# Latent attention: own semaphores for each head's slot of q, reloaded six units ahead, and k in four slots

## Chip, cores and metric

The kernel runs on one core of a Trainium2 chip. The metric is the time of one execution on the device, in microseconds (us). The core's engines are TensorE (PE in the profile; PEld is its loading of weights), VectorE (DVE), ScalarE (ACT), GpSimd (POOL) and SyncE (SP), which issues most of the DMAs. Each engine runs its own instructions in order, and semaphores order the engines among one another.

## What is computed

Two transformer layers on x of 8 x 512 x 128. The change touches only the attention of the second layer, which has 16 heads of 8 elements and gets its keys and values through a latent of 32 elements:

```python
xn = _layernorm(x)
q = (xn @ Wq + bq).reshape(B, S, 16, 8)
latent = xn @ Wl + bl
k = (latent @ Wk + bk).reshape(B, S, 16, 8)
v = (latent @ Wv + bv).reshape(B, S, 16, 8)
scores = jnp.einsum('bihd,bjhd->bhij', q, k) * 8 ** -0.5
attn = jax.nn.softmax(scores, axis=-1)
out = jnp.einsum('bhij,bjhd->bihd', attn, v).reshape(B, S, 128)
out = out @ Wo + bo
```

The rest (layer norms, the first layer's attention with position embeddings, the two mixtures of experts) is the same before and after.

## The kernel before

The program is a chain of phases with a barrier between two. The norm phase of the second layer also projects q and k, splits each into a high and a low part and stores both in DRAM (`latent_q`, `latent_k`). The phase after it, `latent_attention_phase`, is the one that changes.

It works in units. A unit `m` is one head of one batch: 8 x 16 = 128 units. Four heads (`HG = 4`) make a group `it`, so there are 32 groups, four to a batch. All four heads of a group share one tile of k (`k_parts[:, r]`, three blocks of 32 rows: high, low, high), and each head `u` has a slot of q (`q_parts[:, r, u]`) whose rows outside the head are zero, so that one matmul over 96 rows gives high x high, high x low and low x high. `r = it % 2`: there are two sets of slots. Loads of a set all count on one semaphore, `parts_loaded[r]`: three for k and three for each of the four heads.

A unit goes through two passes of scores. First `scores` (L1874): four matmuls of 128 queries by 512 keys (c = 0 to 3) into two banks, and VectorE takes the negated maximum of each row (L1802). SyncE copies the maxima to row 96 of that head's slot of q (`load_maxima`, L1741), where they stand against a row of ones in k. Then `scores_by_keys` (L1883): four matmuls with keys and queries exchanged, which have the maxima subtracted by that row, and ScalarE takes the exponential (L1848). `weigh` (L1896) multiplies the values with it; `sums` (L1903) and `output` (L1913) follow once a group, and the bias row (L1911) once a batch.

TensorE's order is written out in `step`: in step n it interleaves `scores_by_keys` of unit n and `scores` of unit n + 2, chunk by chunk, with the weighing after c = 1, the sums after c = 2 of the third step of a group and the output projection after c = 2 of the fourth. The inner batches run in a hardware loop (`Fori`).

SyncE's order is one list: k and q of groups 0 and 1 first; then for each unit its maxima row, and behind the maxima of a group's second unit (`m % HG == 1`) the k of the next group and the q of its first head, and behind those of the third unit the q of the other three heads. The waits of `load_k` see to it that the set of slots is free.

GpSimd fills `k_parts` with the row of ones in the norm phase (L1545) and, in the attention phase, issues scattered stores of tokens for the experts beside its share of the attention.

Of the kernel before, what the change touches and what calls it, by code (L numbers as in the profile page):

```python
# [17 lines left out]
F32R = mybir.dt.float32r  # L18
# [4 lines left out]
P = 128  # L23
# [1414 lines left out]
class Latent:  # L1438
# [9 lines left out]
    def __init__(self, nc, ctx, d):  # L1448
        def sb(name, shape, dt=F32):
            return ctx.enter_context(nc.sbuf_tensor("la_" + name, shape, dt))  # L1450

        HG, TB = self.HG, d.TB
        self.q_rows, self.k_rows = (nc.dram_tensor(f"latent_{n}", (d.B, 2, P, d.S), F32, kind="Internal").ap()
                                    for n in ("q", "k"))
        self.v = sb("v", [P, d.T])
        self.wo = sb("wo", [P, d.HEADS1 // HG, P])
        self.k_parts = sb("k_parts", [P, 2, d.S], F32R)
        self.vh = sb("vh", [P, HG, TB, 32])
        self.ones_row = sb("ones_row", [P, 1])
        self.bo_row = sb("bo_row", [1, TB, P])  # L1460
        self.sum_rows = sb("sum_rows", [P, P])
        self.counted = {n: nc.alloc_semaphore(name="la_" + n) for n in (
            "zeroed", "parts0", "parts1", "vh_ready", "scores_done", "max_done", "max_rows0", "max_rows1", "max_rows2", "max_rows3", "turned", "exp_done",
            "weighed", "out_kept", "sum_done", "inv_ready", "aT_ready", "y_done", "y_added")}


def latent_programs(nc, ctx, core, d, la, Wl, bl, Wv, bo, Wq, bq, Wk, Wo, turned, score_ps, xnT_done, score_out, xn_done):
# [58 lines left out]
    def on_pool(pool):  # L1526
# [18 lines left out]
        pool.tensor_copy(la.k_parts[:], la.ones_row[:].unsqueeze(2).to_broadcast([P, 2, S])).then_inc(set_up, 1)  # L1545
# [107 lines left out]
def latent_attention_phase(nc, core, d, plan, la):  # L1653
# [6 lines left out]
    with ExitStack() as ctx:  # L1660
# [22 lines left out]
        parts_loaded = sem("parts0"), sem("parts1")  # L1683
        PARTS_LOADED = 3 * (HG + 1) * 16
# [29 lines left out]
        with nc.Block() as block:  # L1714

            @block.sync
            def _(sp):
# [3 lines left out]
                def load_k(it):  # L1721
                    b, g, r = it // GROUPS, it % GROUPS, it % 2
                    sp.wait_ge(zeroed, 2 * min(it, 1) + 3)
                    if it >= 2:
                        sp.wait_ge(turned, TB * HG * (it - 1) + 1)
                    rows = slice(g * F, (g + 1) * F)
                    for t, part in enumerate((0, 1, 0)):
                        sp.dma_start(k_words[t * F:(t + 1) * F, r, :], la.k_rows[b, part, rows]).then_inc(parts_loaded[r], 16)

                def load_q(it, heads):  # L1730
                    b, g, r = it // GROUPS, it % GROUPS, it % 2
                    for u in heads:
                        head = slice((g * HG + u) * DH, (g * HG + u + 1) * DH)
                        for t, part in enumerate((0, 0, 1)):
                            at = t * F + u * DH
                            sp.dma_start(q_words[at:at + DH, r, u, :], la.q_rows[b, part, head]).then_inc(parts_loaded[r], 16)
# [7 lines left out]
                for it in range(2):  # L1744
                    load_k(it)
                    load_q(it, range(HG))
                for m in range(UNITS):
                    load_maxima(m)
                    it = m // HG + 1
                    if 2 <= it < ITS:  # L1750
                        if m % HG == 1:
                            load_k(it)
                            load_q(it, (0,))
                        if m % HG == 2:
                            load_q(it, range(1, HG))
# [111 lines left out]
            def _(pe):  # L1867
                def scores(m, b, g, u, c):
                    r = g % 2
                    if c == 0 and u == 0:  # L1870
                        pe.wait_ge(parts_loaded[r], PARTS_LOADED * (b * (GROUPS // 2) + g // 2 + 1) + 1)
                    if c >= 2 or exists(m - 1):
                        pe.wait_ge(max_done, TB * m + c)
                    pe.matmul(scores_ps[:, c % 2, :], q_parts[0:MAX, r, u, c::TB], k_parts[0:MAX, r, :],  # L1874
                              start=True, stop=True).then_inc(scores_done, 1)

                def scores_by_keys(m, b, g, u, c):
# [5 lines left out]
                    pe.matmul(turned_ps[:, c % 2, :], k_parts[:, r, c * P:(c + 1) * P], q_parts[:, r, u, :],  # L1883
# [980 lines left out]
```

## Time and profile before

| | us |
|---|---|
| median of 3 runs | 3247.21 |
| the runs | 3244.58, 3248.99, 3247.21 |
| the profiled execution's own time | 3245.29 |
| its span, first to last instruction | 3243.6 |
| mean granted clock of TensorE | 0.917 |

The span is what the profile shows from the first to the last instruction of the one profiled execution; that execution's own time is 1.7 us longer, and the median of the runs 1.9 us above that. The latent attention lies from 2317 to 2950 us of the span. The granted clock is a share of the full 2.4 GHz, with 0.5 as the lower level (1.2 GHz).

### The profile page before, as it was taken

Reading aid. Unit: us, or ns where it says so; the run is one execution under the profiler, and the core shown is the slowest. Engines: PE = TensorE matmul, PEld = TensorE weight load, DVE = VectorE, ACT = ScalarE, POOL = GpSimd, SP = SyncE. Lnnn points to the kernel's source line nnn. Section 1 sums busy time; section 2 is a strip of 40 time slices with the busy share of each in tenths; the row PEclk is TensorE's granted clock in tenths of the full one; section 3 lists DMA queues with packets and bytes.
Section 4 is the critical chain, followed back from the end, with each engine's and each line's share of the span. In section 5 each row is a group of like instructions: output and inputs, shape, how many; then the busy total and the mean of one; then the engine's idle time right before and its main releaser. Section 6 shows DMA issues by size and latency. Waiting matters only on the chain. (4 is left out here: it accounts for less than half of the span.)

```text
span 3243.6 us, 48005 instructions
## 1 busy us (share of the span) xinstructions
PE 2653.6 (82%) x12387; PEld 1623.8 (50%) x12388; DVE 2579.8 (80%) x3168; ACT 1972.1 (61%) x3945; POOL 1461.4 (45%) x1329
## 2 busy tenths in 40 slices
PE   4688888888888888888888758874698999898997
PEld 3354444454445444444454436653344444445984
DVE  5799999999999999999999925566676677674556
ACT  2588888777778888877877734432354454443321
POOL 2455555555555555555555510062223323231176
PEclk9899998999998989999999879995799999998999
DMA  6000000000000000000000022134211111112552
GB/s 251 17 25 24 24 24 24 24 22 20 23 24 24 24 24 24 24 24 23 20 23 23 22 60 79 49 84 142 76 35 35 34 33 33 33 36 66 159 158 69
DMA packets 214178, 157.15 MB, mean 48 GB/s; under 512 B 45916, under 2 KB 187986, under 8 KB 212690
## 3 DMA queue, kind: packets, MB, share of 16 engines
q1 hardware_dynamic: 201810, 131.05, 13.2%
q0 software_dynamic: 12288, 25.19, 2.7%
q8 instruction: 31, 0.51, 0.1%
q14 instruction: 49, 0.40, 0.0%
HBM read 80.37 MB, written 58.72 MB: 43 GB/s over the span
## 5 line engine op out<-in xcount | busy, mean ns | idle before, releaser
L1153 DVE COPY_PREDICATED cw_table_ps<-cw_masks,cw_table_ps 128x1024 f32<-128x1024 int16 (+5 forms) x384 | 540.7, 1408 | 51.1 <-DVE cw_table_ps L1153 0.7
L1353 PE MATMUL cw_scores_ps<-cw_kT,cw_qT 128*128 128x512 f32 x1024 | 557.5, 672 | 25.0 <-ACT cw_kT L1220 17.3
L1848 ACT ACTIVATE la_probsT<-la_turned_ps 128x512 f32<-128x512 f32 x512 | 294.7, 598 | 330.6 <-PE la_turned_ps L1883 321.6
L1802 DVE TENSOR_REDUCE la_neg_max<-la_scores_ps 128x1 fp32r<-128x512 f32 x512 | 331.9, 678 | 188.2 <-PE la_scores_ps L1874 177.4
L1372 PE MATMUL cw_turn_ps<-ident,cw_probs 128*128 128x128 f32 x2048 | 317.4, 305 | 178.5 <-ACT cw_probs L1280 113.0
L1234 ACT COPY cw_logits<-cw_scores_ps 128x1024 f32<-128x1024 f32 x256 | 259.2, 1012 | 295.3 <-PE cw_scores_ps L1353 295.3
L1372 PEld LDWEIGHTS cw_turn_ps<-ident,cw_probs 128*128 128x128 f32 x2048 | 253.4, 155 | 319.7 <-issue 161.8
L1280 ACT ACTIVATE cw_probs<-cw_logits,cw_neg_max 128x512 f32<-128x512 f32 x512 | 364.0, 727 | 11.5 <-DVE cw_neg_max L1160 7.6
L1060 POOL CAST cw_shift_f<-cw_shift 128x1280 bf16<-128x1280 int16 x64 | 80.1, 1252 | 589.3 <-DVE cw_masks L1137 589.3
L1874 PE MATMUL la_scores_ps<-la_k_parts,la_q_parts 96*128 96x512 f32 x512 | 244.4, 479 | 69.7 <-DMA la_q_parts<-latent_q 68.8
L1353 PEld LDWEIGHTS cw_scores_ps<-cw_kT,cw_qT 128*128 128x128 f32 x1024 | 201.1, 217 | 191.5 <-issue 155.6
L1160 DVE TENSOR_REDUCE cw_neg_max<-cw_logits 128x4 f32<-128x2048 f32 x128 | 290.3, 2269 | 0.0
L1228 ACT COPY cw_probsT<-cw_turn_ps 128x512 f32<-128x512 f32 x512 | 275.3, 594 | 3.5 <-PE cw_turn_ps L1372 3.4
L1883 PE MATMUL la_turned_ps<-la_q_parts,la_k_parts 128*128 128x512 f32 x512 | 253.9, 496 | 4.2 <-DMA la_q_parts<-la_neg_max 0.8
L1384 PE MATMUL cw_out_ps<-cw_probsT,cw_v 128*64 128x512 f32 x1024 | 251.2, 612 | 5.3 <-ACT cw_probsT L1228 5.3
L1083 POOL TENSOR_TENSOR cw_frac<-cw_frac,cw_slope 128x1280 f32<-128x1280 f32 x64 | 185.8, 2903 | 89.3 <-ACT cw_slope L1262 89.3
L1874 PEld LDWEIGHTS la_scores_ps<-la_k_parts,la_q_parts 96*128 96x128 f32 x512 | 159.3, 311 | 118.3 <-issue 60.9
L1124 DVE TENSOR_TENSOR_SCAN cw_lead<-cw_g_sig,cw_cap 128x1368 f32<-128x1368 f32 x64 | 191.9, 2999 | 28.2 <-ACT cw_g_sig L1246 28.2
L1766 POOL COPY la_vh<-la_v 128x32 f32<-128x32 f32 x128 | 26.9, 210 | 402.5 <-PE la_out_ps L1896 311.1
L1171 DVE TENSOR_TENSOR_SCAN cw_table_ps<-cw_keep,cw_table_ps 128x1368 f32<-128x1368 bf16 x64 | 192.7, 3011 | 2.2
L1088 POOL TENSOR_TENSOR cw_logits<-cw_logits,cw_frac 128x1280 f32<-128x1280 f32 x64 | 185.5, 2899 | 13.4 <-POOL cw_frac L1083 13.4
L2551 POOL DMA_INDIRECT ex_got<-expert_y,plan_slots x128 | 123.3, 963 | 146.5 <-DMA expert_y<-ex_y_out 108.1
(241 smaller groups left out, 5443.6 us busy)
## 6 DMA issues: line engine op xcount, KB each, us to landing
cw_x_batch<-xn_T SPq DMA_DIRECT2D x64, 256.0 KB, 2.4
expert_x<-attn_out SPq DMA_DIRECT2D x6, 2048.0 KB, 26.6
ex_x_in<-expert_x SPq DMA_DIRECT2D x48, 256.0 KB, 3.1
expert_y<-ex_y_out SPq DMA_DIRECT2D x48, 256.0 KB, 2.2
cw_wout<-Wout_dram SPq DMA_DIRECT2D x256, 32.0 KB
la_k_parts<-latent_k SPq DMA_DIRECT2D x96, 64.0 KB
la_q_parts<-latent_q SPq DMA_DIRECT2D x384, 16.0 KB
expert_x<-attn_out SPq DMA_DIRECT2D x5, 1024.0 KB, 10.3
```

Of the source, the lines that this page charges most:

```text
L1153: dve.copy_predicated(rows[:, :, far + 1:H1][:, :, ::-1], masks[:, i, :, far + 1:H1][:, :, ::-1], rows[:, :, 1:H1 - far][:, :, ::-1]).then ...
L1160: dve.tensor_reduce(neg_max[:, h], logits[:, k, h * TB:(h + 1) * TB], AX.X, ALU.max, negate=True).then_inc(max_ready, 1)
L1228: act.copy(probsT[:, c, :], turn_ps[:, c % 2, :]).then_inc(probs_ready, 1)
L1234: act.copy(logits[:, k, b:R:TB, :], scores_ps[:]).then_inc(logits_ready, 1)
L1280: act.activation(probs[:, h, b].rearrange("p c k -> p (c k)"), logits[:, k, h * TB + b, :], ACT.Exp, bias=neg_max[:, h, b:b + 1], accum_ou ...
L1353: op = pe.matmul(scores_ps[:, h, :], qT[:, k, b * P:(b + 1) * P], kT[:, h], start=True, stop=True)
L1372: op = pe.transpose(turn_ps[:, c % 2, b * P:(b + 1) * P], probs[:, h, b, c], core.ident[:])
L1384: pe.matmul(out_ps[half, :], v[:, c, h * DH:(h + 1) * DH], probsT[:, c, :], start=(c < 2), stop=(c >= TB - 2)).then_inc(out_done, 1)
L1802: dve.tensor_reduce(neg_max[:, u, c:c + 1], scores_ps[:, c % 2, :], AX.X, ALU.max, negate=True).then_inc(max_done, 1)
L1848: act.activation(probsT[:, u, c, :], turned_ps[:, c % 2, :], ACT.Exp).then_inc(exp_done, 1)
L1874: pe.matmul(scores_ps[:, c % 2, :], q_parts[0:MAX, r, u, c::TB], k_parts[0:MAX, r, :], start=True, stop=True).then_inc(scores_done, 1)
L1883: pe.matmul(turned_ps[:, c % 2, :], k_parts[:, r, c * P:(c + 1) * P], q_parts[:, r, u, :], start=True, stop=True).then_inc(turned, 1)
```

## The change

Each head's slot of q gets a semaphore of its own (eight), and each of now four slots of k as well (four), in place of the two of before. The k of group `it` goes to slot `g = it % 4`. The q of unit m + 6 is loaded behind the maxima of unit m, after a wait until the slot's former unit, m - 2, has its turned scores; the k of a group is loaded two groups ahead. At the start, k and q of group 0, k of group 1 and then the first maxima row are issued; q of units 4 to 6 follows. TensorE waits for k at a group's first unit and for q at each unit.

```diff
                                     for n in ("q", "k"))
         self.v = sb("v", [P, d.T])
         self.wo = sb("wo", [P, d.HEADS1 // HG, P])
-        self.k_parts = sb("k_parts", [P, 2, d.S], F32R)
+        self.k_parts = sb("k_parts", [P, d.HEADS1 // HG, d.S], F32R)
         self.vh = sb("vh", [P, HG, TB, 32])
         self.ones_row = sb("ones_row", [P, 1])
         self.bo_row = sb("bo_row", [1, TB, P])
         self.sum_rows = sb("sum_rows", [P, P])
         self.counted = {n: nc.alloc_semaphore(name="la_" + n) for n in (
-            "zeroed", "parts0", "parts1", "vh_ready", "scores_done", "max_done", "max_rows0", "max_rows1", "max_rows2", "max_rows3", "turned", "exp_done",
+            "zeroed", "k_loaded0", "k_loaded1", "k_loaded2", "k_loaded3", "q0_loaded0", "q0_loaded1", "q0_loaded2", "q0_loaded3",
+            "q1_loaded0", "q1_loaded1", "q1_loaded2", "q1_loaded3", "vh_ready", "scores_done", "max_done", "max_rows0", "max_rows1", "max_rows2", "max_rows3", "turned", "exp_done",
             "weighed", "out_kept", "sum_done", "inv_ready", "aT_ready", "y_done", "y_added")}
 
 
@@ -1542,7 +1543,7 @@
         pool.affine_select(out=la.ones_row[:], in_=la.ones_row[:], compare_op=ALU.is_equal, fill=0.0, base=-3 * F,
                            pattern=[[0, 1]], channel_multiplier=1).then_inc(set_up, 1)
         pool.wait_ge(set_up, 3)
-        pool.tensor_copy(la.k_parts[:], la.ones_row[:].unsqueeze(2).to_broadcast([P, 2, S])).then_inc(set_up, 1)
+        pool.tensor_copy(la.k_parts[:], la.ones_row[:].unsqueeze(2).to_broadcast([P, d.HEADS1 // HG, S])).then_inc(set_up, 1)
         made = 4
         for out in range(4):
             cols = la.sum_rows[:, 32 * out:32 * out + 32].rearrange("p (h j) -> p h j", h=2)
@@ -1680,8 +1681,9 @@
         y_ps = ps("y_ps", [P, S])
         out_ps = ps("out_ps", [P, S])
 
-        parts_loaded = sem("parts0"), sem("parts1")
-        PARTS_LOADED = 3 * (HG + 1) * 16
+        k_loaded = [sem(f"k_loaded{g}") for g in range(GROUPS)]
+        q_loaded = [[sem(f"q{r}_loaded{u}") for u in range(HG)] for r in range(2)]
+        LOADED = 3 * 16
         F = HG * DH
         MAX = 3 * F
         zeroed = sem("zeroed")
@@ -1719,21 +1721,22 @@
                 maxima_words = neg_max.bitcast(F32)
 
                 def load_k(it):
-                    b, g, r = it // GROUPS, it % GROUPS, it % 2
-                    sp.wait_ge(zeroed, 2 * min(it, 1) + 3)
-                    if it >= 2:
-                        sp.wait_ge(turned, TB * HG * (it - 1) + 1)
+                    b, g = it // GROUPS, it % GROUPS
+                    if b >= 1:
+                        sp.wait_ge(turned, TB * HG * (it - GROUPS + 1) + 1)
                     rows = slice(g * F, (g + 1) * F)
                     for t, part in enumerate((0, 1, 0)):
-                        sp.dma_start(k_words[t * F:(t + 1) * F, r, :], la.k_rows[b, part, rows]).then_inc(parts_loaded[r], 16)
-
-                def load_q(it, heads):
+                        sp.dma_start(k_words[t * F:(t + 1) * F, g, :], la.k_rows[b, part, rows]).then_inc(k_loaded[g], 16)
+
+                def load_q(m):
+                    it, u = m // HG, m % HG
                     b, g, r = it // GROUPS, it % GROUPS, it % 2
-                    for u in heads:
-                        head = slice((g * HG + u) * DH, (g * HG + u + 1) * DH)
-                        for t, part in enumerate((0, 0, 1)):
-                            at = t * F + u * DH
-                            sp.dma_start(q_words[at:at + DH, r, u, :], la.q_rows[b, part, head]).then_inc(parts_loaded[r], 16)
+                    if it >= 2:
+                        sp.wait_ge(turned, TB * (m - 2 * HG + 1) + 1)
+                    head = slice(m % d.HEADS1 * DH, (m % d.HEADS1 + 1) * DH)
+                    for t, part in enumerate((0, 0, 1)):
+                        at = t * F + u * DH
+                        sp.dma_start(q_words[at:at + DH, r, u, :], la.q_rows[b, part, head]).then_inc(q_loaded[r][u], 16)
 
                 def load_maxima(m):
                     r, u = m // HG % 2, m % HG
@@ -1741,18 +1744,19 @@
                     sp.dma_start(q_words[MAX:MAX + 1, r, u, :].rearrange("o (p b) -> o p b", b=TB), maxima_words[:, u, :]
                                  ).then_inc(max_rows[u], 16)
 
-                for it in range(2):
-                    load_k(it)
-                    load_q(it, range(HG))
+                sp.wait_ge(zeroed, 3)
+                load_k(0)
+                for m in range(HG):
+                    load_q(m)
+                sp.wait_ge(zeroed, 5)
+                load_k(1)
                 for m in range(UNITS):
                     load_maxima(m)
-                    it = m // HG + 1
-                    if 2 <= it < ITS:
-                        if m % HG == 1:
-                            load_k(it)
-                            load_q(it, (0,))
-                        if m % HG == 2:
-                            load_q(it, range(1, HG))
+                    for n in range(HG, 7) if m == 0 else (m + 6,):
+                        if n < UNITS:
+                            load_q(n)
+                    if m % HG == 1 and m // HG + 2 < ITS:
+                        load_k(m // HG + 2)
 
             @block.gpsimd
             def _(pool):
@@ -1867,11 +1871,13 @@
             def _(pe):
                 def scores(m, b, g, u, c):
                     r = g % 2
-                    if c == 0 and u == 0:
-                        pe.wait_ge(parts_loaded[r], PARTS_LOADED * (b * (GROUPS // 2) + g // 2 + 1) + 1)
+                    if c == 0:
+                        if u == 0:
+                            pe.wait_ge(k_loaded[g], LOADED * (b + 1) + 1)
+                        pe.wait_ge(q_loaded[r][u], LOADED * (b * (GROUPS // 2) + g // 2 + 1) + 1)
                     if c >= 2 or exists(m - 1):
                         pe.wait_ge(max_done, TB * m + c)
-                    pe.matmul(scores_ps[:, c % 2, :], q_parts[0:MAX, r, u, c::TB], k_parts[0:MAX, r, :],
+                    pe.matmul(scores_ps[:, c % 2, :], q_parts[0:MAX, r, u, c::TB], k_parts[0:MAX, g, :],
                               start=True, stop=True).then_inc(scores_done, 1)
 
                 def scores_by_keys(m, b, g, u, c):
@@ -1880,7 +1886,7 @@
                         pe.wait_ge(max_rows[u], 16 * (b * GROUPS + g + 1) + 1)
                     if c >= 2 or exists(m - 1):
                         pe.wait_ge(exp_done, TB * m + c)
-                    pe.matmul(turned_ps[:, c % 2, :], k_parts[:, r, c * P:(c + 1) * P], q_parts[:, r, u, :],
+                    pe.matmul(turned_ps[:, c % 2, :], k_parts[:, g, c * P:(c + 1) * P], q_parts[:, r, u, :],
                               start=True, stop=True).then_inc(turned, 1)
 
                 def weigh(m, it, u, half):
```

SyncE's order follows from loops, so here are the rows that it comes to. In them, `la_k_parts<-latent_k` is a load of k (32 rows of 512), `la_q_parts<-latent_q` one of q (8 rows of 512, one head and block), and `la_q_parts<-la_neg_max` a maxima row; x3 means three in a row. First SyncE at the start of the phase and through the first groups, before the change:

```order
L1728 DMA la_k_parts<-latent_k 32x512 x3
L1736 DMA la_q_parts<-latent_q 8x512 x12
L1728 DMA la_k_parts<-latent_k 32x512 x3
L1736 DMA la_q_parts<-latent_q 8x512 x12
L1741 DMA la_q_parts<-la_neg_max 1x128x4 x6
L1728 DMA la_k_parts<-latent_k 32x512 x3
L1736 DMA la_q_parts<-latent_q 8x512 x3
L1741 DMA la_q_parts<-la_neg_max 1x128x4
L1736 DMA la_q_parts<-latent_q 8x512 x9
L1741 DMA la_q_parts<-la_neg_max 1x128x4 x3
```

Twelve q loads follow k twice before the first maxima row; then k and the first head's q of a group stand ahead of a maxima row, and the other nine behind it. The same place with the change:

```order
L1729 DMA la_k_parts<-latent_k 32x512 x3
L1739 DMA la_q_parts<-latent_q 8x512 x12
L1729 DMA la_k_parts<-latent_k 32x512 x3
L1744 DMA la_q_parts<-la_neg_max 1x128x4
L1739 DMA la_q_parts<-latent_q 8x512 x9
L1744 DMA la_q_parts<-la_neg_max 1x128x4
L1739 DMA la_q_parts<-latent_q 8x512 x3
L1729 DMA la_k_parts<-latent_k 32x512 x3
L1744 DMA la_q_parts<-la_neg_max 1x128x4
L1739 DMA la_q_parts<-latent_q 8x512 x3
L1744 DMA la_q_parts<-la_neg_max 1x128x4
L1739 DMA la_q_parts<-latent_q 8x512 x3
```

The second dozen of q has moved behind the first maxima row and has shrunk to nine; from there on each maxima row has three q loads behind it, and k follows those of every fourth.

## Rows read from the trace of the kernel before

**Rows 1.** The page: costliest groups; busy, mean ns, idle before and its releaser.

```profile
L1874 PE MATMUL la_scores_ps<-la_k_parts,la_q_parts 96*128 96x512 f32 x512 | 244.4, 479 | 69.7 <-DMA la_q_parts<-latent_q 68.8
```

**Rows 2.** Waits, 2350 to 2930 us: who waited for whom; us, times, longest.

```profile
PE la_scores_ps L1874 <- DMA la_q_parts<-latent_q: 56.9, 30, 2.5
```

**Rows 3.** SyncE's queue in order of time: start, us, engine, line, operation.

```profile
2740.42 1.46 SPq L1728 DMA_DIRECT2D la_k_parts<-latent_k  x3
2741.93 1.00 SPq L1736 DMA_DIRECT2D la_q_parts<-latent_q  x3
2743.51 0.47 SPq L1741 DMA_DIRECT2D la_q_parts<-la_neg_max  x1
2744.03 3.19 SPq L1736 DMA_DIRECT2D la_q_parts<-latent_q  x9
```

**Rows 4.** Timeline of TensorE, one group; idle before in brackets.

```profile
2741.76 0.40 PE L1874 MATMUL la_scores_ps<-la_k_parts,la_q_parts 96*128 96x512 f32 x1
...
2745.42 0.39 PE L1874 MATMUL la_scores_ps<-la_k_parts,la_q_parts 96*128 96x512 f32 x1
...
2748.67 0.62 PE L1874 MATMUL la_scores_ps<-la_k_parts,la_q_parts 96*128 96x512 f32 x1 [1.84 <-DMA la_q_parts<-latent_q]
...
2751.03 0.40 PE L1874 MATMUL la_scores_ps<-la_k_parts,la_q_parts 96*128 96x512 f32 x1
...
2755.42 0.40 PE L1874 MATMUL la_scores_ps<-la_k_parts,la_q_parts 96*128 96x512 f32 x1
...
2759.84 0.40 PE L1874 MATMUL la_scores_ps<-la_k_parts,la_q_parts 96*128 96x512 f32 x1
```

**Rows 5.** Timeline of VectorE in the same group.

```profile
2742.20 2.69 DVE L1802 TENSOR_REDUCE la_neg_max<-la_scores_ps 128x1 fp32r<-128x512 f32 x4
```

**Rows 6.** Stretches: length, busy time and count per engine, PEclk, DMA share, GB/s.

```profile
2347.62:2917.27 569.65, 511.06 (x2153) 270.38 (x2152) 397.04 (x585) 277.43 (x494) 173.26 (x261) 0.93 0.13 34
2603.23:2622.57 19.34, 17.43 (x77) 9.23 (x76) 14.00 (x22) 9.58 (x18) 7.07 (x11) 1.00 0.13 34
2720.70:2740.42 19.72, 17.80 (x75) 9.40 (x74) 13.66 (x21) 9.57 (x18) 6.01 (x10) 0.91 0.13 34
2740.42:2758.50 18.08, 16.16 (x75) 8.95 (x74) 13.65 (x21) 9.59 (x18) 6.00 (x10) 1.00 0.14 37
2425.77:2444.28 18.51, 16.16 (x75) 8.94 (x74) 13.65 (x20) 9.57 (x18) 6.15 (x10) 1.00 0.15 38
2552.80:2556.20 3.40, 3.40 (x12) 1.00 (x12) 1.38 (x2) 0.60 (x1) 1.77 (x2) 0.52 0.06 19
```

**Rows 7.** Timeline of TensorE at 2552 us.

```profile
2552.49 0.81 PE L1874 MATMUL la_scores_ps<-la_k_parts,la_q_parts 96*128 96x512 f32 x1 [1.97 <-DMA la_q_parts<-latent_q]
```

**Rows 8.** SyncE's queue at the start of the phase.

```profile
2320.68 4.04 SPq L1736 DMA_DIRECT2D la_q_parts<-latent_q  x12
...
2330.11 17.41 SPq L1741 DMA_DIRECT2D la_q_parts<-la_neg_max  x6
```

**Rows 9.** Timeline of TensorE at the start of the phase.

```profile
2326.09 1.24 PE L1874 MATMUL la_scores_ps<-la_k_parts,la_q_parts 96*128 96x512 f32 x2 [11.94 <-DMA la_q_parts<-latent_q]
```

**Rows 10.** Timeline of TensorE and its weight loads, 17th scores matmul.

```profile
2339.02 0.31 PEld L1874 LDWEIGHTS la_scores_ps<-la_k_parts,la_q_parts 96*128 96x128 f32 x1 [0.20 <-issue]
2339.06 0.58 PE L1874 MATMUL la_scores_ps<-la_k_parts,la_q_parts 96*128 96x512 f32 x1
```

**Rows 11.** Timeline of GpSimd in the norm phase.

```profile
2209.63 1.04 POOL L1545 CAST la_k_parts<-la_ones_row 128x1024 fp32r<-128x1024 f32 x1
...
2246.42 1.27 POOL L1563 TENSOR_TENSOR lat_q_lo<-lat_q_full,lat_q_hi 128x512 fp32r<-128x512 f32 x1 [32.69 <-ACT lat_q_full L1621]
```

**Rows 12.** One line's instructions, L1741, the maxima rows: time from issue to landing.

```profile
DMA to landing us min/median/max: 1.9/1.9/3.6
```

**Rows 13.** SyncE's queue in the first groups.

```profile
2347.62 2.26 SPq L1728 DMA_DIRECT2D la_k_parts<-latent_k  x3
```

**Rows 14.** Timeline of TensorE at 2350 us.

```profile
2350.66 0.50 PE L1883 MATMUL la_turned_ps<-la_q_parts,la_k_parts 128*128 128x512 f32 x1 [0.82 <-DMA la_q_parts<-la_neg_max]
```

## The prediction

> **What bounds the kernel now.** I looked first for who waits for the loads that the change moves, then for what the queue that issues them does, and last for what limits the work between two stalls. The page's row for the scores matmul on TensorE carries 69.7 us of idle time ahead of it, 68.8 of them until a load of q lands [rows 1]. The waits say how that is spread: in the steady part of the latent attention, 56.9 us in 30 waits, 1.9 us each [rows 2]. There are 32 groups of four heads, so this is one wait a group.
>
> SyncE's queue shows why. In a group it issues three k loads and the first head's three q loads (from 2740.42 and 2741.93), one maxima row at 2743.51, and then nine q loads that take from 2744.03 to 2747.22 [rows 3]. They are all for the next group and count on one semaphore, so the first scores matmul of that group waits for the last of them, although its own head's loads were issued 4.3 us sooner. On TensorE it starts at 2748.67 after 1.84 us idle [rows 4], 1.45 us after the last issue.
>
> TensorE does not wait on anything else for long. It and VectorE take turns: the two score banks are each written by a matmul and read by a maximum, and VectorE has 2.69 us of maxima in one piece beside it [rows 5]. TensorE's third scores matmul (c = 2) makes a good marker, since it follows the weighing in every step. From 2741.76 to 2745.42 a step without stall takes 3.66 us; the next, with the stall, 5.61 (to 2751.03); then 4.39 (sums inside), 4.42 (output projection inside), to 2759.84 [rows 4]. Together 18.08.
>
> The granted clock is the second thing. The group 2740.42 to 2758.50 ran at 1.00 and took 18.08 us; the one before it had clock 0.91 and took 19.72; one with the bias row of a new batch, clock 1.00, 19.34 [rows 6]. In the slow ones the clock is at its lower level (1.2 of 2.4 GHz) for a stretch that follows the stall: 0.52 in the 3.40 us from 2552.80, TensorE busy throughout [rows 6], where a stall of 1.97 us ended at 2552.49 [rows 7]. The whole steady part, 29 groups, has mean clock 0.93 and takes 569.65 us.
>
> **The change, part by part.** The span is 3243.6 us, the profiled execution's own time 3245.3, and the median of the runs shown 3247.2. The sum is made against 3245.3, and 1.9 is added at the end.
>
> *The stall.* The q of unit m + 6 is now issued behind the maxima of unit m, and is used by scores that TensorE issues in step m + 4. The maxima of m are issued at the end of step m - 2 or the start of m - 1, so at least four steps, 14.6 us, lie between, against 1.45 from issue to use now. The load waits for the turned scores of unit m - 2, which TensorE has issued ahead of the last scores of m; the maxima of m come later, so this wait is met when SyncE comes to it. What is queued behind it, the next maxima, loses nothing. The stall goes, and what it cost is the step's length less that of an undisturbed one: 5.61 - 3.66 = 1.95 us. VectorE's reciprocal and ScalarE's copy keep their places, so nothing else in that step is late. Thirty times 1.95 = 58.5 us.
>
> *The clock.* A group at full clock with stall takes 18.08; 29 would take 524.3. Seven start a batch, at 19.34 - 18.08 = 1.26 us more, 8.8 in all. The remainder, 569.65 - 524.3 - 8.8 = 36.5 us, is what the lower clock costs; at 19.72 - 18.08 = 1.64 each that is 22 of 29 groups. The clock's record has 22 such stretches in the steady part; each begins within 2 us of the end of a stall, and none in a step without one. One of them stands in the rows [rows 6, 7]. I therefore take all 36.5 as saved; the lower bound is 0.
>
> *The Trainium skill, TensorE: Matmul & The Clock Gate, "HAM oscillation — how this bites in real kernels", puts a fall of the clock down to idle gaps longer than the ones that we see here. By that rule these stalls would not be its cause, the falls would stay, and the sum would be 36.5 us smaller; that is a rival below.* The rows stand against it: the falls come behind 1.9 us stalls.
>
> *The start.* SyncE now issues k and twelve q loads from 2320.68 in 4.04 us, 0.34 each, and the first scores start 1.37 us after their end, at 2326.09 [rows 8, 9]. Unit 0 needs only its own three: 9 x 0.34 = 3.0 us sooner. The first maxima row, at 2330.11, stood behind a second dozen; it now stands behind three k loads only, so it keeps its distance to the first scores and comes 3.0 us sooner too. I take 3.0.
>
> *More waits on TensorE.* Each unit's first scores matmul waits for its q as well; before, only each group's did. The one place where that double wait was already met is the 17th scores matmul, head 0 of the second group: the weight load shows 0.20 us of issue, the matmul behind it no idle time at all [rows 10]. So 0 in the sum, with 124 x 0.20 = 25 us as the bound above.
>
> *Setup.* GpSimd fills k_parts of twice the size, so 1.04 us more at 2209.63; its next work after the setup waits 32.7 us for ScalarE [rows 11]. Zero, while that cover is there; without it 1 us. The ten further semaphores are counted up on SyncE in the same stretch. Zero.
>
> *The maxima.* This is where the change can hurt. Each maxima row is now followed by three q loads of 16 KB, and each fourth also by k. Turned scores of a unit need its maxima row two steps after its scores. One row, with k loads behind it from 2347.62, took 3.6 us to land instead of 1.9 [rows 12, 13], and TensorE waited 0.82 us for it [rows 14]. So the slack over two quick steps is 3.6 - 1.9 - 0.82 = 0.9 us. The landing times of the other rows, some with k right behind, have median 1.9 [rows 12]; I take 1.9, and a bound of 3.6 for all. Slack as small as that stands only where two quick steps follow each other, and the second of two late rows there costs nothing more, since the first has already moved the step: 3.6 everywhere costs 0.82 x 30 = 25 us.
>
> *The Trainium skill, DMA: Bandwidth & Descriptors, "Queues, rings and completion order", says that an engine takes the descriptors of one issuer in ring order. By that the maxima row behind the k loads pays for their bytes: 3 x 64 KB over 16 engines at the page's 27 GiB/s is an estimate of 0.4 us, which is less than the slack; the sum would be the same, unless the k loads stand nearer to the row than they do.*
>
> Sum: 58.5 + 36.5 + 3.0 = 98.0. 3245.3 - 98.0 = 3147.3, and with the 1.9, **3149 us**. Groups of one kind differ: 18.51 stands beside 18.08 at the same clock [rows 6], 0.43 x 29 = 12 us, so this case's own range is 3137 to 3161.
>
> **The rivals.**
> 1. *The wait moves to the maxima row.* For it: the 3.6 us landing beside k loads, and q loads now behind each row [rows 12 to 14]. Against it: the median of 1.9. Up to 25 us given back: 3174.
> 2. *The clock falls stay.* For it: falls come in only some groups, so something else than the stall takes part. Against it: none begins away from a stall. Gain 61.5: 3186.
> 3. *Slower.* The traffic of small loads that SyncE puts beside each maxima row makes it land so late that it sets the step. From a unit's turned scores to the issue of the row two units on is 2 x 3.66 - 1.9 - 0.9 = 4.5 us. A group is two such rounds, and takes 19.64 now (569.65 / 29), so it decides from 19.64 / 2 - 4.5 = 5.3 us of landing: 3.4 more than the median, 1.7 more than the longest. At 5.8 us it would be 1.0 a group, 32 us slower, less the 3.0 of the start: 3276.
> 4. *The change does nothing that counts.* Should q still arrive late, say because SyncE is held by the wait for turned scores, the time stays near 3247. The 14.6 us of lead speak against it.
>
> **How the numbers follow.** Forecast 0.70; rival 1 0.12; rival 2 0.09; no change 0.05; slower 0.04. A measurement of this kernel can tell about 0.2% (6.5 us) from no change. The first three cases all end faster by more: 0.91; same 0.05; slower 0.04. The range takes the forecast's lower end and rival 1 with a little of its scatter, 3137 to 3176, and leaves out rivals 2 to 4, 0.18.
>
> **What would show it.** Waits of the scores matmul for latent_q: gone but for the first. In SyncE's queue, one maxima row and three q loads every 3.7 to 4.4 us, with k behind each fourth. Third scores matmuls 3.66, 3.66, 4.39, 4.42 apart, a group 16.1 (17.4 with the bias row), 29 groups about 477 us, and mean clock above 0.98 in them. First scores near 2323.1, first maxima row near 2327.1. Landing of the maxima rows 1.9 us. The prediction is wrong if TensorE's waits for la_neg_max come to more than a few microseconds, if the clock still falls to 0.5 in steps without a stall, or if the gaps ahead of the turned scores grow with the extra wait.

## The result, and the profile after

| | before | after |
|---|---|---|
| median of 4 runs, us | 3247.2 | 3145.0 |
| lowest and highest | 3244.6, 3249.0 | 3143.5, 3148.9 |
| span of the profiled execution | 3243.6 | 3142.1 |

The ratio is 0.9688 with an interval of 0.9671 to 0.9705: 102 us less, where 98 were predicted.

First the page's rows for the first pass of scores: busy, mean ns, idle before and its releaser. The scores matmul's idle time was 69.7 us [rows 1] and is now 10.0, of which 8.8 is the very first load.

```profile
L1880 PE MATMUL la_scores_ps<-la_k_parts,la_q_parts 96*128 96x512 f32 x512 | 238.8, 468 | 10.0 <-DMA la_q_parts<-latent_q 8.8
L1806 DVE TENSOR_REDUCE la_neg_max<-la_scores_ps 128x1 fp32r<-128x512 f32 x512 | 331.2, 679 | 92.6 <-PE la_scores_ps L1880 80.4
```

Who waited for whom from 2345 to 2840 us (us in total, times, longest). No wait for `latent_q` is left in it (before: [rows 2]). The wait that could have replaced it, the one for the maxima row, comes to 0.7 us.

```profile
DVE la_neg_max L1806 <- PE la_scores_ps L1880: 72.6, 114, 1.6
...
PEld la_scores_ps L1880 <- DVE la_neg_max L1806: 10.1, 54, 0.2
...
PEld la_turned_ps L1889 <- DMA la_q_parts<-la_neg_max: 0.7, 2, 0.4
```

TensorE's timeline, the third scores matmul of five steps in a row. The distances are 4.38, 4.43, 3.67 and 3.67, together 16.15 us, where a group took 18.08 [rows 4]. The step that held the stall is now as long as its neighbour.

```profile
2581.59 0.39 PE L1880 MATMUL la_scores_ps<-la_k_parts,la_q_parts 96*128 96x512 f32 x1
...
2585.97 0.40 PE L1880 MATMUL la_scores_ps<-la_k_parts,la_q_parts 96*128 96x512 f32 x1
...
2590.40 0.40 PE L1880 MATMUL la_scores_ps<-la_k_parts,la_q_parts 96*128 96x512 f32 x1
...
2594.07 0.40 PE L1880 MATMUL la_scores_ps<-la_k_parts,la_q_parts 96*128 96x512 f32 x1
...
2597.74 0.40 PE L1880 MATMUL la_scores_ps<-la_k_parts,la_q_parts 96*128 96x512 f32 x1
```

Stretches (columns as in [rows 6]): 28 groups from one load of k to the same load 28 groups on, and two single groups, the first with the bias row of a new batch. The granted clock is 1.00 in all of them; in the steady part of before it was 0.93 [rows 6].

```profile
2342.60:2804.44 461.84, 459.05 (x2079) 251.84 (x2080) 382.89 (x565) 265.82 (x476) 166.46 (x250) 1.00 0.16 41
2556.51:2574.06 17.55, 17.48 (x77) 9.25 (x78) 14.02 (x22) 9.53 (x17) 6.02 (x10) 1.00 0.17 41
2590.21:2606.36 16.15, 16.08 (x75) 8.96 (x76) 13.65 (x21) 9.47 (x17) 5.98 (x10) 1.00 0.17 41
```

SyncE's queue in part of one group. After each maxima row come three q loads, and k stands behind those of one row in four. SyncE is free again 0.7 us or more before the next maxima row; in [rows 3] it issued from 2740.42 to 2747.22 with one gap of 0.6 us.

```profile
2588.49 0.47 SPq L1744 DMA_DIRECT2D la_q_parts<-la_neg_max  x1
2589.01 1.16 SPq L1739 DMA_DIRECT2D la_q_parts<-latent_q  x3
2590.21 1.23 SPq L1729 DMA_DIRECT2D la_k_parts<-latent_k  x3
2592.16 0.47 SPq L1744 DMA_DIRECT2D la_q_parts<-la_neg_max  x1
2592.67 1.16 SPq L1739 DMA_DIRECT2D la_q_parts<-latent_q  x3
2595.82 0.47 SPq L1744 DMA_DIRECT2D la_q_parts<-la_neg_max  x1
```

The start of the phase, SyncE's queue. The first k load is the anchor, since this execution reached it 3.0 us sooner (2316.36 against 2319.37) through code that the change does not touch.

```profile
2316.36 1.26 SPq L1729 DMA_DIRECT2D la_k_parts<-latent_k  x3
2317.66 4.04 SPq L1739 DMA_DIRECT2D la_q_parts<-latent_q  x12
2321.74 1.24 SPq L1729 DMA_DIRECT2D la_k_parts<-latent_k  x3
2324.14 0.56 SPq L1744 DMA_DIRECT2D la_q_parts<-la_neg_max  x1
```

And TensorE's first scores:

```profile
2320.40 1.21 PE L1880 MATMUL la_scores_ps<-la_k_parts,la_q_parts 96*128 96x512 f32 x2 [8.80 <-DMA la_q_parts<-latent_q]
```

They come 4.04 us after the anchor, against 6.72 before ([rows 9] less 2319.37), while the twelve q loads are still being issued. The maxima row comes 7.78 us after it, against 10.74 [rows 8].

### The profile page after: what moved, and what is told of

It is laid out like the page before. It is cut to its first block and busy times, and to the rows that moved or that the text cites. A ratio compares the mean times of both kernels' runs of the same rounds, so it can differ in the third digit from the quotient of the medians.

```text
span 3142.1 us, 48034 instructions
## 1 busy us (share of the span) xinstructions
PE 2609.3 (83%) x12387; PEld 1611.9 (51%) x12388; DVE 2579.9 (82%) x3168; ACT 1969.8 (63%) x3945; POOL 1460.7 (46%) x1329
## 5 line engine op out<-in xcount | busy, mean ns | idle before, releaser
L1889 PE MATMUL la_turned_ps<-la_q_parts,la_k_parts 128*128 128x512 f32 x512 | 244.4, 478 | 3.6 <-ACT la_probsT L1852 0.5
L1078 POOL TENSOR_TENSOR attn_out<-cw_y,attn_out 128x512 f32 (+1 forms) x128 | 163.0, 1273 | 56.8 <-ACT cw_y L1270 37.9
```

The source lines that it names most:

```text
L1889: pe.matmul(turned_ps[:, c % 2, :], k_parts[:, g, c * P:(c + 1) * P], q_parts[:, r, u, :], start=True, stop=True).then_inc(turned, 1)
```

## The experiments

Each kernel was timed against the kernel before on the same chip. The changed kernel itself, run again among them, gave 3145.3 us, ratio 0.9697 (0.9680 to 0.9713). Three chips were used: the kernel before has a median of 3243.9 us on the first (`sem_only`, `order_only`, `own_last` and the changed kernel), 3245.6 on the second (`own_last6`, `k_ahead`, `split_weigh`) and 3243.2 on the third (`short_stall`, `three_banks`), so some 2 us of a difference between kernels of different chips mean nothing.

> The changed kernel itself once more, as the yardstick for the other three. Theory: 0.969 of the time of before (its first measurement), steady stretch with granted clock 1.00, groups of 16.1 us.

### Either half of the change alone

The change does two things that could each remove the stall: it lets a head wait for its own loads only, and it issues them long ahead. `sem_only` is the kernel before with its order of loads and two slots of k, but a semaphore for each slot (here and below, `...` stands for parts that are left out):

```diff
-sp.dma_start(q_words[at:at + DH, r, u, :], la.q_rows[b, part, head]).then_inc(parts_loaded[r], 16)
+sp.dma_start(q_words[at:at + DH, r, u, :], la.q_rows[b, part, head]).then_inc(q_loaded[r][u], 16)
...
-                    if c == 0 and u == 0:
-                        pe.wait_ge(parts_loaded[r], PARTS_LOADED * (b * (GROUPS // 2) + g // 2 + 1) + 1)
+                    if c == 0:
+                        if u == 0:
+                            pe.wait_ge(k_loaded[r], LOADED * (b * (GROUPS // 2) + g // 2 + 1) + 1)
+                        pe.wait_ge(q_loaded[r][u], LOADED * (b * (GROUPS // 2) + g // 2 + 1) + 1)
```

> The kernel before with own semaphores for each head's slot of q, but SyncE's order of loads and the two slots of k left as they were. Theory (the wait was for loads of other heads, the own loads being done 4.3 us sooner): the stall is gone, clock 1.00 in the steady stretch, and nearly all of the gain is there, 95 us; only part of the start is missing, since the first maxima row still stands behind 24 loads of q: 3149 to 3153 us, ratio 0.970 to 0.972. Rival (the lead of six units is what counts, because loads issued in one group come too late for their own unit as well): units 1 to 3 of a group wait in place of unit 0, at least half of the 58 us of stall stays and the clock goes on falling: 3190 us or more.

`order_only` is the changed kernel with its order and its four slots of k, but with the one count for all fifteen loads of a group:

```diff
-sp.dma_start(q_words[at:at + DH, r, u, :], la.q_rows[b, part, head]).then_inc(q_loaded[r][u], 16)
+sp.dma_start(q_words[at:at + DH, r, u, :], la.q_rows[b, part, head]).then_inc(parts_loaded[r], 16)
...
```

> The changed kernel's order of loads and its four slots of k, but again one semaphore for all 15 loads of a group (two in all, used in turn). Theory: the last q of a group is issued behind the maxima of the unit six before it, some two steps ahead of the group's first scores, so the common semaphore is full in time: no stall, clock 1.00, and as fast as the changed kernel but for the first scores, which wait for 15 loads again (3 us): 3146 to 3152 us, ratio 0.969 to 0.971. Rival (own semaphores are needed): a stall of about 1 us stays in each group, and the time lies at 3180 us or more.

Measured: 3148.9 us, ratio 0.9705 (0.9689 to 0.9721), and 3148.2 us, 0.9703 (0.9687 to 0.9719). Here are 480 us of the steady part of each, first `sem_only`:

```profile
2350.00:2830.00 480.00, 475.19 (x2161) 260.75 (x2160) 397.10 (x587) 275.36 (x494) 174.00 (x262) 1.00 0.16 41
```

and `order_only`:

```profile
2350.00:2830.00 480.00, 477.24 (x2164) 261.91 (x2165) 399.39 (x589) 276.71 (x497) 173.27 (x261) 1.00 0.16 41
```

Clock 1.00 in both, and no wait for `latent_q`. So the two halves do not add up: each removes the whole stall, and with it the whole loss of clock. In `sem_only` the loads still sit where they did, and the first head's three, issued ahead of the maxima row, are early enough. What the added waits cost is read from `order_only` and the changed kernel, which have the same order of loads: 32 waits for loads in the one, 160 in the other, and the one with more waits is 2.9 us faster, with intervals of 5 us each way. No price of the waits shows. Both kernels are some 3 us above the changed one, which the intervals do not tell from nothing; each lacks a part of the gain at the start. In `order_only` the first scores start 6.75 us after the first k load (4.04 in the changed kernel), in `sem_only` the first maxima row goes out 10.74 us after it (7.78).

### Own semaphores, but the needed load last

`own_last` has the changed kernel's semaphores and slots; the loads are back in their old places, and the q of the group's first head goes last:

```diff
...
+                        if m % HG == 1:
+                            load_k(it)
+                            for u in (1,):
+                                load_q(it * HG + u)
+                        if m % HG == 2:
+                            for u in (2, 3, 0):
+                                load_q(it * HG + u)
```

> The changed kernel with its own semaphores and four slots of k, but the loads of q where the kernel before had them, and in the order heads 1, 2, 3, 0, so that the first unit of a group waits for the last of twelve. Theory (own semaphores and slots do nothing by themselves, the stall is the time until the own load lands, and the clock falls because of it): the stall of 1.8 us is back in each group, the granted clock falls to 0.5 behind some 22 of 30 again, and the time is that of before within 4 us, ratio 0.998 to 1.001. Rival for the clock (the falls had to do with the semaphores, the slots or the loads' burst, not with the stall): clock near 1.00 all the same, 36 us faster than before, ratio 0.988.

Measured: 3246.9 us, ratio 1.0005 (0.9995 to 1.0014). The same 480 us, and the wait in them:

```profile
2350.00:2830.00 480.00, 427.96 (x1796) 226.10 (x1796) 332.15 (x489) 232.47 (x413) 145.39 (x219) 0.93 0.13 34
...
PE la_scores_ps L1886 <- DMA la_q_parts<-latent_q: 47.5, 25, 2.5
```

The stall is back, 1.9 us each, and so are the falls of the clock, 23 of them. Where the needed load goes out last, the four slots of k and the own semaphores give nothing; together with `sem_only` this says that an own semaphore helps when the load that it counts is issued ahead of the others, and not otherwise.

### Does the clock follow the stall, and how closely?

Two kernels move the last load nearer. `own_last6` sends heads 1 and 2 behind the second unit's maxima row and 3 and 0 behind the third's (`for u in (1, 2)` and `for u in (3, 0)` in the piece above). `short_stall` moves the k loads behind the first unit's row besides:

```diff
+                        if m % HG == 0:
+                            load_k(it)
                         if m % HG == 1:
-                            load_k(it)
```

> As the kernel that puts the first head's loads last, but six of the twelve q loads (heads 1 and 2) are issued one unit sooner, so that head 0 is the last of six instead of nine behind the third unit's maxima row. The own load then lands some 1.06 us sooner: a stall of 0.8 us instead of 1.8, costing about 0.9 x 30 = 27 us. Theory A (any stall of this kind makes the clock fall): 27 + 36 = 63 us slower than the changed kernel, ratio to before 0.988. Theory B (a stall of 0.8 us leaves the clock alone): 27 us slower than the changed kernel, clock 1.00, ratio 0.977.

> Own_last6 with the loads of k moved to the first unit of a group, so that SyncE is not late with the maxima row behind them and the stall is shorter, about 0.8 us a group instead of 1.35. Theory: the number of falls of TensorE's clock goes down with the length of the stall, step by step: 22 with 1.84 us, 14 with 1.35 us, so 0 to 8 with 0.8 us. Then the time is that of the changed kernel plus 30 x 0.8 = 24 us and 0 to 13 us for the falls: 3169 to 3185 us, a ratio of 0.977 to 0.982. Rival: any stall at this place brings the clock down in about half of the groups or more, whatever its length: 14 or more falls of 1.64 us, 3192 us or more, a ratio of 0.984 or more.

Measured: `own_last6` 3214.1 us, ratio 0.9907 (0.9890 to 0.9924), and `short_stall` 3178.5 us, 0.9797 (0.9781 to 0.9813). First `own_last6`, its wait and stretch:

```profile
PE la_scores_ps L1886 <- DMA la_q_parts<-latent_q: 34.8, 26, 2.1
...
2350.00:2830.00 480.00, 441.92 (x1899) 236.64 (x1900) 349.87 (x516) 244.01 (x434) 152.92 (x231) 0.95 0.14 35
```

Here I had mis-sized the stall: 1.34 us, not 0.8. SyncE's queue shows why. With k and six q loads behind the second unit's row, the next maxima row goes out late, and the rest with it:

```profile
2493.19 0.47 SPq L1744 DMA_DIRECT2D la_q_parts<-la_neg_max  x1
2493.70 1.51 SPq L1729 DMA_DIRECT2D la_k_parts<-latent_k  x3
2495.26 2.01 SPq L1739 DMA_DIRECT2D la_q_parts<-latent_q  x6
2497.31 0.47 SPq L1744 DMA_DIRECT2D la_q_parts<-la_neg_max  x1
```

`short_stall` removes that, and its wait is the intended one:

```profile
PE la_scores_ps L1887 <- DMA la_q_parts<-latent_q: 23.4, 28, 1.5
...
2350.00:2830.00 480.00, 453.73 (x2043) 247.77 (x2043) 376.47 (x555) 264.21 (x470) 163.14 (x247) 1.00 0.15 38
```

The four kernels with a stall once a group, side by side (falls counted in the clock's record of the steady part; the kernel before by [rows 2, 6]):

| | mean stall, us | falls, about 29 groups | above the changed kernel, us |
|---|---|---|---|
| before | 1.9 | 22 | 99 |
| own_last | 1.9 | 23 | 102 |
| own_last6 | 1.34 | 14 | 69 |
| short_stall | 0.84 | 0 | 33 |

(The last column is each median less the 3145.3 of the changed kernel among them; for the kernel before its median there, 3243.9, is taken.) `short_stall` has a stall in every group and no fall at all, and its cost is the stalls: its steps from one weighing to the next, in the group after 2500 us, are 4.44, 3.67, 4.62 and 4.40, which makes 17.13 where the changed kernel has 16.15; 0.98 x 30 = 29 of the 33 us. For `own_last6`, 14 x 1.64 = 23 us are the falls' and 46 are left for some 30 stalls, 1.5 each. So falls and stalls are separable costs, and the falls hang on the stall: the theory put down for `short_stall` holds (3169 to 3185 us, 0 to 8 falls). What I expected of `own_last6` did not come out, 27 or 63 us above the changed kernel against 69, since its stall was not the one that I had meant to make. One stall's own length does not say whether a fall follows: `own_last6` has falls behind stalls of 0.94 to 2.07 us and none behind others of 0.91 to 1.64, and `short_stall` has none behind one of 1.52.

### How near the maxima row may be loaded with k

`k_ahead` puts the k loads right ahead of the third unit's maxima row instead of behind the second's q loads:

```diff
+                    if m % HG == 2 and m // HG + 2 < ITS:
+                        load_k(m // HG + 2)
...
-                    if m % HG == 1 and m // HG + 2 < ITS:
-                        load_k(m // HG + 2)
```

> The changed kernel with the three k loads of a group moved from behind the second unit's maxima row to right before the third unit's, after the wait for its maxima. The row is thus issued 1.25 us later, against a slack that was put at 0.9 us, and has 192 KB of k ahead of it. Theory (slack 0.9 us, landing 1.9 us unchanged): 0.35 us lost in each group, 10 us in all, ratio to before 0.972. Rival (the row also pays for the bytes of k ahead of it, 0.4 us): 0.75 us a group, 23 us, ratio 0.976. If the slack is really larger than 1.25 us: no change against the changed kernel, 0.969.

Measured: 3154.6 us, ratio 0.9723 (0.9706 to 0.9739), 9.3 us above the changed kernel. In its SyncE queue the row follows k directly, 1.28 us after k's start:

```profile
2598.58 1.23 SPq L1729 DMA_DIRECT2D la_k_parts<-latent_k  x3
2599.86 0.47 SPq L1746 DMA_DIRECT2D la_q_parts<-la_neg_max  x1
```

and its waits in the 480 us show who pays, once a group:

```profile
PEld la_turned_ps L1889 <- DMA la_q_parts<-la_neg_max: 21.5, 28, 1.9
...
PE la_turned_ps L1889 <- DMA la_q_parts<-la_neg_max: 7.1, 15, 1.5
```

The row is 1.28 us late and the slack that the prediction worked out is 0.9, so 0.38 us a group, 11 us over 30: near the 9.3 measured, which the intervals leave uncertain by some 5 us. A slack of this size fits, and the changed kernel stays within it because k goes out after a maxima row and not before one.

The Trainium skill, DMA: Bandwidth & Descriptors, "Queues, rings and completion order", has an engine take the descriptors of one issuer in ring order, and by it the prediction had an estimate of 0.4 us a group (12 us) for the bytes of k that a row would have to wait for. The trace shows no such price: the 30 rows that follow k directly land 1.87 us after their issue in the median, and so do the others.

One of these waits also had a fall of the clock behind it, the only one in the steady part of this kernel. No q load is waited for there, so it is TensorE's stall that counts, whichever load it is for:

```profile
2399.84 0.57 PE L1889 MATMUL la_turned_ps<-la_q_parts,la_k_parts 128*128 128x512 f32 x1 [1.53 <-DMA la_q_parts<-la_neg_max]
...
2400.13:2403.54 3.41, 3.41 (x12) 1.05 (x11) 1.38 (x2) 1.19 (x2) 2.45 (x3) 0.50 0.08 15
```

### Can the remaining longer steps be evened out?

With the stall gone, VectorE has 2.69 us of maxima and a reciprocal of 0.95 in a quick step of 3.67, so it is the busiest there, and it runs dry in the two longer steps. Two kernels try this. `split_weigh` weighs one head after c = 1 and the other after c = 3, to spread TensorE's long pieces:

```diff
-                        if c == 1 and exists(n - 2 - half):
-                            weigh(n - 2 - half, *last, half)
+                        if c % 2 == 1 and exists(n - 2 - half):
+                            weigh(n - 2 - half, *last, half, (last[1] + c // 2,))
```

> The changed kernel with TensorE's weighing of a step cut in two: one head after the second chunk, the other after the fourth, in place of both after the second. Theory (what bounds a step now is that VectorE runs dry behind 1.06 us of weighing, and TensorE then waits for its maxima): with 0.53 us in each place VectorE is fed more evenly, a step of 3.66 us nears VectorE's own 3.53, and the longer steps with sums or output projection lose some as well: 0.1 to 0.5 us a step, 15 to 60 us faster than the changed kernel, ratio to before 0.950 to 0.965. Rival (TensorE's own queue sets the step): no change, 0.969.

Measured: 3226.2 us, ratio 0.9937 (0.9920 to 0.9954), 81 us above the changed kernel. The theory fell. TensorE's timeline of `split_weigh` has four matmul records in a weighing, one head:

```profile
2581.91 1.05 PE L1902 MATMUL la_out_ps<-la_probsT,la_vh 128*32 128x512 f32 x4
...
2584.03 1.05 PE L1902 MATMUL la_out_ps<-la_probsT,la_vh 128*32 128x512 f32 x4
```

and that of the changed kernel eight, two heads, in the same time:

```profile
2580.26 1.07 PE L1902 MATMUL la_out_ps<-la_probsT,la_vh 128*32 128x512 f32 x8
```

The two heads write different blocks of 32 rows of `out_ps`, and together they cost what one does. Split, the weighing costs 1.05 us twice, 128 x 1.06 = 136 us more work in all, of which 81 show. The rest cannot have gone into idle time, since the changed kernel's TensorE has hardly any (459.05 us busy of 461.84). A likelier place are stretched records, in which TensorE is held back without a gap: from 2345 to 2800 us, 96 of the changed kernel's 440 scores matmuls last 0.6 us or more, and none of the 385 of `split_weigh`. How much of the missing 55 us this makes was not tested.

```profile
2591.59 0.62 PE L1880 MATMUL la_scores_ps<-la_k_parts,la_q_parts 96*128 96x512 f32 x1
...
2594.07 0.40 PE L1880 MATMUL la_scores_ps<-la_k_parts,la_q_parts 96*128 96x512 f32 x1
```

The Trainium skill, TensorE: Matmul & The Clock Gate, "Part 3: Packing small matmuls — row/col tiling", has the rule that small matmuls with outputs in different blocks of 32 run at the same time. The trace agrees, with 1.07 us for eight records against 1.05 for four.

`three_banks` gives the scores a third PSUM bank, so that TensorE can be further ahead of VectorE:

```diff
-        scores_ps = ps("scores_ps", [P, 2, S])
+        scores_ps = ps("scores_ps", [P, 3, S])
+        BANKS = (0, 1, 2) * 5 + (1,)
+        SINCE = [next(d for d in range(1, 17) if BANKS[p - d] == BANKS[p]) for p in range(16)]
...
```

`BANKS` names the bank of each of a group's 16 scores matmuls, `SINCE` says how many matmuls ago the same bank was written; the waits and both uses of the banks follow from them.

> The changed kernel with a third PSUM bank for the scores, so that TensorE may compute a unit's scores while VectorE still reads two earlier ones. Theory: of a group's 16.15 us the steps of 3.67 us are VectorE's (2.69 us of maxima and 0.95 us of reciprocals and the rest), and in the two longer steps (4.38 and 4.43 us) VectorE runs dry because its next scores come late; with a third bank the scores wait there and VectorE can even the steps out: up to (4.40 - 3.67) x 2 = 1.5 us a group, 44 us over 30 groups, and at least half of it: 3100 to 3123 us, a ratio of 0.956 to 0.963. Rival: the two longer steps are set by TensorE's own work in them, by ScalarE or by the slots in which the turned scores stand, and not by the scores' banks; then nothing changes, a ratio of 0.968 to 0.971.

Measured: 3125.6 us, ratio 0.9631 (0.9615 to 0.9647), the fastest kernel here: some 20 us below the changed one and 118 below that of before. Its third scores matmuls are 3.33, 3.67, 4.18 and 4.21 apart, 15.39 a group:

```profile
2583.92 0.40 PE L1883 MATMUL la_scores_ps<-la_k_parts,la_q_parts 96*128 96x512 f32 x1
...
2587.25 0.40 PE L1883 MATMUL la_scores_ps<-la_k_parts,la_q_parts 96*128 96x512 f32 x1
...
2590.92 0.40 PE L1883 MATMUL la_scores_ps<-la_k_parts,la_q_parts 96*128 96x512 f32 x1
...
2595.10 0.40 PE L1883 MATMUL la_scores_ps<-la_k_parts,la_q_parts 96*128 96x512 f32 x1
...
2599.31 0.40 PE L1883 MATMUL la_scores_ps<-la_k_parts,la_q_parts 96*128 96x512 f32 x1
```

That is 0.76 us less a group, half of the 1.5 that would be there if VectorE never ran dry, and the time is 2.6 us above the range of 3100 to 3123 that I expected. The gain is also not where the theory put it: the two longer steps have lost only 0.20 and 0.22 us (from 4.38 and 4.43), and 0.34 has come from one of the quick ones (3.67 to 3.33). VectorE's timeline has it idle still in the step with the sums:

```profile
2591.35 0.69 DVE L1808 TENSOR_REDUCE la_neg_max<-la_scores_ps 128x1 fp32r<-128x512 f32 x1 [0.89 <-PE la_scores_ps L1883]
2592.68 0.69 DVE L1808 TENSOR_REDUCE la_neg_max<-la_scores_ps 128x1 fp32r<-128x512 f32 x1 [0.63 <-PE la_scores_ps L1883]
```

The same two gaps, 0.89 and 0.63 us, stand in that step of the changed kernel (at 2598.17 and 2599.50), so the scores' banks set little of it. TensorE shows no gap in that stretch, which points to TensorE's own work. But its records can hide waits, and its weight loads for the turned scores wait for ScalarE as long in this kernel as in the changed one (125.5 and 125.7 us from 2345 to 2840); no run separates the two. The rival's "nothing changes" fell, but for most of the two longer steps it was right.

## Why the prediction was right, point by point

- **The stall**, 58.5 us. The waits are gone, and the step that held one has gone from 5.61 to 3.67 us; the prediction had 3.66. The cause is tested: `sem_only` and `order_only` take the stall away in two ways, and `own_last` brings stall and time back.
- **The clock**, 36.5 us. In the 29 groups of the steady part, stall and clock were to give 29 x 1.95 + 36.5 = 93.1. The 28 groups above take 461.84 us, seven bias rows among them, and with one more plain group 478.0, against 569.65 [rows 6]: 91.6. What is missing is that a group with the bias row is 17.55 where I had 17.4, and a plain one 16.15, 0.02 more than 18.08 - 1.95. That the falls came from the stalls I had argued only from where they stood. `own_last` shows it: with the changed kernel's semaphores and slots, the stalls bring 23 falls back, while both halves alone have neither. `short_stall` shows that short stalls can stay without falls.
- **The start**, 3.0 us: 2.7 to the first scores and 2.96 to the first maxima row.
- **More waits on TensorE**, 0 with a bound of 25 us: the changed kernel, with 128 more waits than `order_only`, is not slower. (The bound counted 124 waits; with the 128 of the code it is 26 us.) **Setup**, 0: the first k load stands at 2316.36, and between 2315.6 and 2322.2 in the other kernels, with and without the larger k_parts, on both sides of the 2319.37 of before. In that scatter the bound of 1 us would not show.
- **The maxima row**, 0 with a bound of 25: 0.7 us of waits, landing 1.9 us in the median as before. `k_ahead` shows the 0.9 us of slack by overdrawing it.
- **The sum.** From the first load of k to the last output projection the phase took 2958.34 - 2319.37 = 639.0 us before and 2858.81 - 2316.36 = 542.5 after: 96.5, where 98.0 were predicted. The other 5.0 of the 101.5 by which the spans differ lie in phases whose code the change leaves alone, 3.0 ahead and 2.0 behind. The other kernels, whose code there is the same as well, scatter by more: the first k load stands between 2315.6 and 2322.2, and the part behind the last output projection takes 281.8 to 285.0 us (285.3 before, 283.3 after). So these 5.0 need no cause in the change. They made up for the 1.5 us that the phase gave less than forecast; that part of the agreement is luck.

Of the rivals, the first (the wait moves to the maxima row) would have needed rows that land more than 0.9 us late as a rule; the median row lands in 1.9 us as before, and the waits come to 0.7 us. The second (the clock falls stay) fell with the rows of the changed kernel. The rule that stood beside it, of the Trainium skill, TensorE: Matmul & The Clock Gate, "HAM oscillation — how this bites in real kernels", puts falls down to idle gaps longer than these. Here stalls of 1.3 and 1.9 us in the mean had falls behind them, and without a stall there was none in the steady part of any kernel, so the measurement decides against it. The third and fourth had nothing for them: landing is 1.9 us in the median and 3.4 at most, where the third needed 5.3.

What the prediction did not see is that the change does the same thing twice. It said that the stall goes because the load is 14.6 us ahead; the semaphores alone, with loads where they were, do it too.

## What to carry to other kernels

When a wait counts several loads on one semaphore, look which of them the waiting instruction needs: ordering the loads or counting them apart may each be the whole gain, as here, and then the simpler is enough. Counting apart helps only if the needed load is not itself the last. A stall of TensorE costs its own length and, where the granted clock falls behind it, nearly that much again (1.9 and 1.64 us here); count the falls in the clock's record before you price the stall. After the stall is gone, look at the next pair that takes turns: a third bank between TensorE and VectorE was worth some 20 us here.

## What the runs showed of the hardware

- Stalls of 1.3 to 1.9 us in the mean, once in 18 to 20 us on a TensorE that is otherwise nearly always busy, were followed by a fall of the granted clock from 2.4 to 1.2 GHz: in 22 or 23 of 29 groups with 1.9 us, in 14 with 1.34 us, in none with 0.84 us. One more fell behind a stall of 1.53 us for another load (`k_ahead`). A single stall's length does not decide it (0.94 us had a fall behind it, 1.64 us none); what else does is left open.
- Two heads' weighing matmuls in different blocks of 32 output rows take 1.07 us, one head's take 1.05.
